# Copying attention results out of their bank on ScalarE in place of VectorE

**Trace summary.** One profiled execution on the slowest core, in us unless ns is written; L12 is line 12 of the kernel. 1 busy time (PEld: TensorE's weight loads), 2 busy tenths in 40 slices (PEclk: granted clock), 3 DMA queues, 4 the chain that ended last, 5 costly groups with the idle time before them and its releaser, 6 DMA issues.

```text
span 743.7 us, 11819 instructions
## 1 busy us (share of the span) xinstructions
PE 630.2 (85%) x4348; PEld 282.7 (38%) x4348; DVE 389.9 (52%) x935; ACT 506.9 (68%) x621; POOL 241.3 (32%) x270
## 2 busy tenths in 40 slices
PE   3399899689985578998998879799999999699994
PEld 1123333224433112331221213121167678478882
DVE  2852511674765652354340644920069976877573
ACT  2488799577673479678899868989954554335552
POOL 5452634222134010211200013330044754356563
PEclk9689999889997599999999989999999999989997
DMA  4230013300002510000010660000020000000000
GB/s 153 76 98 2 1 45 100 88 2 1 1 2 56 134 39 1 1 0 1 1 26 24 171 201 2 1 1 1 1 57 1 1 1 1 0 15 15 2 15 14
DMA packets 18580, 25.15 MB, mean 34 GB/s; under 512 B 3352, under 2 KB 10392, under 8 KB 18520
## 3 DMA queue, kind: packets, MB, share of 16 engines
q1 hardware_dynamic: 17016, 21.07, 9.9%
q0 software_dynamic: 640, 2.10, 1.0%
q10 hardware_dynamic: 864, 1.20, 0.7%
HBM read 6.40 MB, written 1.05 MB: 10 GB/s over the span
## 4 chain that ended last, share of the span: by engine, by line
PE 53%; issue 20%; DVE 11%; ACT 10%; POOL 4%; DMA 1%; DVEq 0%; POOLq 0%; ACTq 0%
PE ps L1342 18%; ACT prob L612 10%; PE ps L1317 10%; PE ps L1375 4%; PE ps L1377 4%; PE ps L1376 4%; PE ps L1413 2%; PE ps L1416 2%; PE ps L1414 2%; PE ps L1420 2%; PE ps L1270 1%; DVE h L935 1%; PE ps L1239 1%; DVE h L902 1%; POOL h_lo L426 1%
## 5 line engine op out<-in xcount | busy, mean ns | idle before, releaser
L612 ACT ACTIVATE prob<-ps 128x1024 f32<-128x1024 f32 x400 | 383.1, 1027 | 79.7 <-PE ps L1317 78.5
L1342 PE MATMUL ps<-prob,v_cur 128*32 128x256 f32 (+2 forms) x2304 | 242.8, 489 | 33.3 <-issue 30.6
L1317 PE MATMUL ps<-qaug,kaug 64*128 64x512 bf16 (+3 forms) x896 | 158.0, 375 | 42.4 <-DMA qaug<-shT 20.4
L426 POOL TENSOR_TENSOR h_lo<-h,h_hi 128x512 fp32r<-128x512 f32 x78 | 103.3, 1325 | 127.2 <-ACT h_hi L631 81.9
L1317 PEld LDWEIGHTS ps<-qaug,kaug 64*128 64x128 bf16 x896 | 38.5, 93 | 229.0 <-ACT prob L612 159.5
L446 POOL TENSOR_SCALAR_AFFINE_SELECT prob<-prob 128x256 f32<-128x256 f32 x128 | 55.7, 454 | 131.9 <-ACT prob L612 130.2
L860 DVE COPY o_all<-ps 128x512 f32<-128x512 f32 x32 | 22.1, 690 | 145.0 <-PE ps L1342 144.8
L624 ACT ACTIVATE gate_act<-ps 128x512 f32<-128x512 f32 x72 | 43.2, 601 | 73.8 <-PE ps L1377 73.7
L1342 PEld LDWEIGHTS ps<-prob,v_cur 128*32 128x32 f32 x2304 | 52.2, 109 | 108.1 <-issue 91.9
L1375 PE MATMUL ps<-xT_hi,moe_hi 128*128 128x512 f32 x144 | 58.0, 403 | 5.5 <-DVE h L902 4.8
L935 DVE TENSOR_TENSOR h<-gate_act,ps 128x512 f32<-128x512 f32 x72 | 49.3, 685 | 24.0 <-PE ps L1377 21.1
(11 more groups left out here) (169 smaller groups left out, 688.5 us busy)
## 6 DMA issues: line engine op xcount, KB each, us to landing
kaug<-kpart SPq DMA_DIRECT2D x48, 96.0 KB
qaug<-qpart SPq DMA_DIRECT2D x48, 96.0 KB
moe_raw<-in_moe SPq DMA_DIRECT2D x18, 192.0 KB, 4.0
ctxT<-o_all SPq DMA_DIRECT2D x8, 256.0 KB, 3.4
denT<-o_all POOLq DMA_DIRECT2D x8, 256.0 KB, 4.7
kaug<-kpart SPq DMA_DIRECT2D x24, 64.0 KB
x<-in_x SPq DMA_DIRECT2D x2, 512.0 KB, 5.7
out<-x SPq DMA_DIRECT2D x4, 256.0 KB, 2.3
```

What stands on the lines that cost most here:

```text
L426: nc.gpsimd.tensor_tensor(h_lo[:, r, :], h_32[:, r, :], h_hi[:, r, :].bitcast(F32), ALU.subtract)\
L612: nc.scalar.activation(prob[:, g % RING, :, :], ps[:, 2 * (g % SB):2 * (g % SB) + 2, :], ACT.Exp, scale=SCALE[LAYER[i]]).then_inc(sem("exp ...
L1317: last = nc.tensor.matmul(ps[:, buf + a, col:col + count], kaug[half, p, kt * P:(kt + 1) * P], qaug[half, p, first:first + count], start=T ...
L1342: last = nc.tensor.matmul(ps[j:j + VW, O_BANK, col:col + count], v_cur[:, (PAIRS * i + p) % 3, kt, a, :], prob[:, (BASE[i] + p * n + chunk ...
```

**Starting point.**

| | before |
|---|---|
| median of 3 runs | 746.36 us (744.89 to 746.95) |
| profiled execution | 745.45 us, span 743.7 us |
| TensorE (PE) busy | 630.2 us, 85% |
| ScalarE (ACT) busy | 506.9 us, 68% |
| VectorE (DVE) busy | 389.9 us, 52% |
| GpSimd (POOL) busy | 241.3 us, 32% |
| chain that ended last | PE 53%, issue 20%, DVE 11%, ACT 10%, POOL 4% |
| granted clock of TensorE, mean | 0.946 |

**Task.**

```python
x = x + _layernorm(_L0_attn_ref(_layernorm(x), ...))   # causal attention, 16 heads of 8
x = x + _layernorm(_L0_ffn_ref(_layernorm(x), ...))    # silu(gate) * up, hidden size 384
x = x + _layernorm(_L1_attn_ref(_layernorm(x), ...))   # attention over all keys, 16 heads of 8
x = x + _layernorm(_L1_ffn_ref(_layernorm(x), ...))    # routed experts: 4 of 16, and 2 shared
# in an attention:
scores = jnp.einsum('bhqd,bhkd->bhqk', q, k)
attn = jax.nn.softmax(scores * scale, axis=-1)
ctx = jnp.einsum('bhqk,bhkd->bhqd', attn, v)
```

**Change tried.** ScalarE gets a function `take_results`, called inside its loop over chunks two exponentials after the last one of a pair, or after the loop for the last pair. `TAKEN_BY_ACT` names the pairs for which it makes the copy: all eight of attention 1, three of attention 2, two of attention 3. VectorE, for those pairs, only waits for the copy; it goes on to load the values of a later pair as before.

```diff
+TAKEN_BY_ACT = {0: (), 1: range(PAIRS), 2: (0, 1, 3), 3: (0, 3)}
...
+            def take_results(i, p):
+                if p == 0:
+                    act.wait_ge(sem("ctx_stored"), 16 * STORES * i)
+                    act.wait_ge(sem("den_stored"), 16 * STORES * i)
+                act.wait_ge(sem("pv_done"), BASE[i] + (p + 1) * len(score_chunks(CAUSAL[LAYER[i]])))
+                nc.scalar.activation(o_all[:, p, :], ps[:, O_BANK, :], ACT.Copy).then_inc(sem("o_taken"), 1)
...
             def attention(i, side):
                 turn = next(side, None)
                 for k in range(CHUNKS_OF[i]):
                     g = BASE[i] + k
+                    n = len(score_chunks(CAUSAL[LAYER[i]]))
...
                     nc.scalar.activation(prob[:, g % RING, :, :], ps[:, 2 * (g % SB):2 * (g % SB) + 2, :], ACT.Exp,
                                          scale=SCALE[LAYER[i]]).then_inc(sem("exp_done"), 1)
+                    if k >= n and k % n == 2 and k // n - 1 in TAKEN_BY_ACT[i]:
+                        take_results(i, k // n - 1)
                     if turn is not None and k >= turn:
                         turn = next(side, None)
+                if PAIRS - 1 in TAKEN_BY_ACT[i]:
+                    take_results(i, PAIRS - 1)
                 for _ in side:
                     pass
...
             def evacuate(i, p):
-                if p == 0 and i:
-
-                    dve.wait_ge(sem("ctx_stored"), 16 * STORES * i)
-                    dve.wait_ge(sem("den_stored"), 16 * STORES * i)
-                dve.wait_ge(sem("pv_done"), BASE[i] + (p + 1) * len(score_chunks(CAUSAL[LAYER[i]])))
-                nc.vector.tensor_copy(o_all[:, p, :], ps[:, O_BANK, :]).then_inc(sem("o_taken"), 1)
+                if p in TAKEN_BY_ACT[i]:
+                    dve.wait_ge(sem("o_taken"), PAIRS * i + p + 1)
+                else:
+                    if p == 0 and i:
+
+                        dve.wait_ge(sem("ctx_stored"), 16 * STORES * i)
+                        dve.wait_ge(sem("den_stored"), 16 * STORES * i)
+                    dve.wait_ge(sem("pv_done"), BASE[i] + (p + 1) * len(score_chunks(CAUSAL[LAYER[i]])))
+                    nc.vector.tensor_copy(o_all[:, p, :], ps[:, O_BANK, :]).then_inc(sem("o_taken"), 1)
```

**Effect.** The kernel now needs 3.9% less time.

The changed kernel takes 717.09 us, the median of 4 runs (716.7 to 718.32), beside 746.65 us (744.89 to 747.3) for the kernel before on the same chip. The ratio is 0.961, 95% interval 0.959 to 0.9631: 29.6 us less, outside the predicted range of 720 to 739 us.

The account below looks back on a forecast made before the run. The prediction took TensorE and ScalarE to work in lockstep, with TensorE held at pair ends until VectorE copied the results out. Its terms were -25 - 5 + 5 + 7 = -18 us, so 728 us, range 720 to 739.

Parts of the forecast that it names:

- Waits removed: Before value products in second to fourth attention: nearly all of 27.5 us in 13 waits for VectorE's copy goes, counted 25 us.
- Clock: Value products after some six waits: they run at a higher granted clock once the waits go, estimated 5 us won.
- ScalarE's copies: At pair hand-overs: 13 added copies of about 0.6 us, 7.8 us at most, counted as 5 us after ScalarE's idle time.
- Given back: At fixed chunks TensorE, arriving earlier, waits for VectorE's projection, feed-forward and routing chains, hardly shortened: 7 us lost.
- The rival of the prediction: In the three attentions VectorE's chains set the pace: all 27.5 us return, ScalarE pays 7.8 us, about 752 us; slower: chance 0.04.

**Why the prediction was right in direction and too small in size.**

The kernel before had VectorE copy each finished pair's results out of their only bank, in the order of VectorE's instructions, often behind several microseconds of normalisation or feed-forward work, while TensorE stood. The prediction was: 25 us of waits removed, 5 us won by a higher clock, 5 us paid by ScalarE, 7 us given back in later waits for VectorE's other results, -18 us in all, 728 us. Measured were 717.09 beside 746.65 us, -29.6 us. A stretch in what follows runs from the fourth exponential of one pair of heads to the fourth of the next; pairs are numbered from 0.

The main cause of the measured outcome is that eight of these copies no longer stand behind VectorE's side work. The eight waits came to 24.8 us (3.10, 5.17, 1.91, 3.13, 1.52, 2.11, 5.81 and 2.06 us), and the stretches that hold them became 30.8 us shorter. What shows that it is the place in the order, and not an equal worth of each moved copy or VectorE's load:
- with only the five copies on ScalarE for which VectorE had been in time, the kernel took 748.10 us beside 746.27 us for the kernel before, nothing won;
- with all thirteen on ScalarE and 0.69 us of unused work given back to VectorE at each of the 13 places, it took 719.87 us beside 746.27 us, so nearly all of the gain stayed;
- with only the eight late ones moved it took 723.60 us, and with all thirteen 716.82 us on the same chip. That difference of 6.8 us lies mostly at the end of pair 2 of the second attention, where a fresh wait of 5.61 us opened because TensorE arrived about 10 us earlier while VectorE was still in its chain.

No run kept the copies on VectorE at an earlier place in its order, which would part the place from the engine altogether.

Term by term:
- **Waits removed, 25 us predicted.** Near: the eight waits of 24.8 us left 1.8 us behind (0.50, twice 0.42, three times 0.14 us), so 23.0 us went. All waits before the value products in the three attentions fell from 27.5 to 4.5 us.
- **Clock, 5 us predicted, as an estimate over six waits.** The mechanism was right, the size somewhat low. Filling four of the waits with matmuls in the kernel before kept the granted clock at full level there (1.00 in place of 0.80 between 130 and 156 us) and shortened the four stretches by 5.03 us, though VectorE's copies still stood behind its side work. A further 2.5 us, not tested by a run, lie in the stretch with the 1.91 us wait and the preparation of the next attention, which became 4.4 us shorter. Of these, 1.8 us fall before GpSimd's step of the normalisation (12.11 us before and 8.44 us after from the start of the stretch), where the kernel before had 3.4 us at half clock and the changed one none. The half-clock time of the whole stretch fell from 22.2 to 12.9 us, but it doesn't measure the loss: a second profile of the changed kernel had 18.9 us of it and took 34.88 us in place of 34.59 us. Together about 7.5 us, if all of that is the clock.
- **ScalarE's copies, 5 us predicted.** The eight stretches with such a copy and no wait that went grew by 1.64 us in sum (from -0.16 to +0.18 us each in the second attention, +0.17 to +0.48 us in the last two). For the five others, 0.18 us each for four in the second attention and 0.47 us for one in the third add an estimated 1.2 us at most: 2.8 us. A copy cost less than its 0.60 us: ScalarE had idled some 0.5 us at such a hand-over before, and the next exponential started 0.49 us after the copy did. A further delay of 0.28 us behind each copy lengthened the three attentions by 2.2 of 3.6 us, all of it in the second and third; in the fourth the stretches behind gave it back. The size was some 2 us too high.
- **Given back, 7 us predicted. This is the step that failed.** It said that VectorE's chains of projection, feed-forward and routing "aren't shortened except by 0.69 us a copy", and that TensorE, arriving earlier, will wait for them. Shown was 1.0 us: one stretch of the last attention, where VectorE still makes the copy behind a normalisation, grew by 0.97 us, with a new wait of 0.90 us in it; 0.69 us more load on VectorE lengthened it by another 0.60 us. The stretches beside the feed-forward of the second attention are unchanged to 0.04 us (14.24 and 14.28, 19.78 and 19.78 us), and the waits of TensorE for normalised inputs are 16.1 us before and 16.4 us after over the whole kernel. The term had no row behind it, and the timeline of the kernel before had the slack. VectorE had the normalised inputs of the feed-forward beside the second attention ready at 163.86 us, and TensorE took them up at 171.25 us, 7.39 us later; in the changed kernel it was 159.32 and 161.77 us, still 2.45 us apart, without a wait. Before and after (start and duration in us, engine, line, operation):

```profile
161.57 2.29 DVE L734 TENSOR_SCALAR xn<-x,mv,ln 128x128 f32<-128x128 f32 x8
...
171.25 0.66 PE L1239 MATMUL ps<-consts,xn 128*128 128x128 f32 x4
```

```profile
156.88 2.44 DVE L747 TENSOR_SCALAR xn<-x,mv,ln 128x128 f32<-128x128 f32 x8
...
161.77 0.65 PE L1255 MATMUL ps<-consts,xn 128*128 128x128 f32 x4
```

The sum by what was measured or estimated: -23.0 - 7.5 + 2.8 + 1.0 = -26.7 us, beside -28.4 us from the first exponential to the last (505.7 and 477.3 us). The 1.7 us between stay open. The spans differ by 28.0 us (743.7 and 715.7 us), and the 1.6 us from there to the difference of the medians are within the runs' own spread. The rival of the prediction was that all the waits come back as waits for normalised inputs and hidden values while ScalarE pays 7.8 us, about 752 us; from 746.4 us its own terms give 754.2 us. It fell: those for normalised inputs grew by 0.3 us. What did come back came as waits before value products, 0.90 us in the changed kernel and 5.61 us with only the eight copies moved.

The Trainium skill, "PSUM — Partial Sum Buffer", section "Engine vs sequencer instructions", calls the queues of ScalarE and VectorE strictly first in, first out. The trace agrees: in the kernel before, a 0.69 us copy started at 150.11 us, right behind thirteen small operations of 0.17 us that didn't concern it, and TensorE had waited 5.17 us. The Trainium skill also advises, in "TensorEngine Tiling (Array Packing)", section "PSUM Bottleneck", to use both ScalarE and VectorE to empty PSUM. Here that paid for the copies that VectorE could not reach in time; for five that it could, the kernel took 748.10 us beside 746.27 us.

**What to carry to other kernels.**

A short copy that frees the only bank of an accumulation belongs on the engine whose queue is short at that moment, not on the one that has the most idle time in sum: VectorE was busy 52% and ScalarE 68%, and ScalarE was the better one. Choose the places by the waits, then look again after each step, because the schedule shifts: a copy that was in time before (pair 2 here) held TensorE up for 5.6 us once the ones ahead of it were mended. Don't book a give-back unless a row shows the later instruction that will wait, and how long its input had been ready.

**What the runs showed of the hardware.**

- The loss of clock isn't tied to the length of a wait alone. Nearly the same wait before the same value products (2.11 us in the kernel before, 2.10 us in the one with filled waits) was followed by full clock in the first and by 3.4 us at half clock in the second, with a stretch of 17.23 and 18.43 us. One pair of the first attention, whose instructions no kernel here changes, took 11.41 us in two traces and 12.8 us, with 3.4 us at half clock, in the six others. Such differences of 1.2 to 1.4 us between profiles of equal code are as large as some effects sought.
- A matmul can still run at full clock right behind a wait and fall later: in the kernel before, behind the 3.10 us wait, the first eight value products took 0.64 us and the next eight, 1.1 us later, took 1.08 us.
- The ScalarE copy of a 128x512 bank took 0.60 us, VectorE's 0.69 us. The Trainium skill, "VectorE: DVE Perf Modes", section "The TRN2 errata — SBUF-src ops pay a fixed extra latency per instruction", gives 172 cycles plus one an element at 1.2 GHz for ScalarE out of PSUM, and 120 plus one an element at 0.96 GHz for VectorE. An estimate by that page is 0.57 and 0.66 us, about 5% below both durations here.
